# Moving the third query tile's transposes to VectorE, and the value products behind the next step's second score tile

## The chip, the cores and the metric

The kernel runs on 1 core of one Trainium2 chip. The metric is the device time of one execution in microseconds (us); the median of three runs is given. TensorE (PE) does the matrix products, VectorE (DVE), ScalarE (ACT) and GpSimd (POOL) the elementwise work, SyncE (SP) issues nearly all transfers. SBUF is the memory on the core, PSUM the eight banks that PE writes.

## What is computed

One transformer layer over 8 sequences of 512 tokens, width 128, all in 32-bit floats. What matters here is the attention of 16 heads of size 64:

```python
q, k, v = jnp.einsum('bsx,xAnh->Abnsh', input, w)
a = jnp.einsum('bnqh,bnkh->bnqk', q, k) * h ** (-0.5)
...
a = a + relative_causal(pos_scores)
mask = jnp.tril(jnp.ones((s, s), dtype=bool))
a = jax.nn.softmax(jnp.where(mask, a, NEG_INF), axis=-1)
o = jnp.einsum('bnqk,bnkh->bqnh', a, v).reshape(b, s, n * h)
...
x = x + ga * _L0_attn_ref(h, ...)
h = _layernorm(x, axis=-1) * (1 + cb) + sb
x = x + gb * _L0_ffn_ref(h, ...)
```

The second half (`_L0_ffn_ref`) routes each token to one of 16 experts with 256 places each and applies a two-layer network.

## The kernel before, in words

**Steps.** The attention runs in 64 steps j = 8 b + a: b is the sequence ("batch"), a the pair of heads. A step has eight score tiles k = 0 to 7: the first head's four query tiles of 128 rows, then the second head's, each in the order 3, 2, 1, 0 (`ORDER`). Since the mask is causal, query tile q needs only 128 (q + 1) keys, so the tiles are 512, 384, 256 and 128 columns wide. `par = a % 2` picks one of two probability buffers `prob`.

**One score tile** goes through four engines. PE multiplies queries and keys in split form (`scores`: `qhi khi`, `qhi klo`, `qlo khi`) into one of two banks. DVE adds the mask, negates and takes the row maximum (`srow`, `nmax`). ACT takes the exponential with the row sum (`exps`, into `prob`). After a head's four tiles DVE takes reciprocals (`recip`) and POOL multiplies them in (`divide`, tile 3 first).

**The order is written out by hand.** Each engine has its own `step(...)` that walks k = 0 to 7 and puts other work behind certain tiles; semaphores (`s[...]`) tie the engines together. On PE, in step j: with tile 4 the next pair's first query projection (`project_q`, before the tile), with tile 5 its key projection (`project_k`), with tile 1 a value projection (`project_v`), with tile 2 the output projection of step j - 2 (`project_out`), and at the end, behind tile 7, the value products of step j - 1 (`weighted`) and the second query projection. Tile 0 of a step waits for `kl`: DVE's `low_k` must have written `klo`, the low half of the first head's keys. DVE does that at the end of its own step, behind tiles 6 and 7, when ACT has evicted the keys (`evac_k`, behind tile 5).

**Probabilities have to be transposed** before the value products. Of each head's ten 128x128 blocks (1 + 2 + 3 + 4, `prob` is 1280 columns wide):

- query tiles 0 to 2, six blocks, are transposed by PE in two groups of three (`PAIRED`), behind tiles 0, 1, 2 and 4 of the next step (`TURN`), and evicted to `pt` by ACT (`evac_pt`), the last group between tiles 4 and 5.
- query tile 3 (`TOP`) is transposed by DVE in blocks of 32x32 into `quads` (`transpose_top`; the first head behind tile 6 of the same step, the second behind tile 2 of the next). For that, ACT writes the exponentials of tile 3 through a permuting view. Four transfers per head (`move_quads`, each 32 partitions of `quads` to 128 of `top`) put the blocks in place.

**Work once per batch** stands between the tiles of certain steps: layer norms, turning the residual, logits, gating, choice and places of the routing (`after_attention`, `before_attention` on DVE; `root`, `normed1`, `normed2`, `modulate` on POOL; `turn_a`, `turn_x`, `logits_t`, `turn_l`, `places` on PE). On PE they use the bank `xtb`, which is also `prb[1]`, the bank of the second query projection and of the value projection.

## Time and profile before

| | us |
|---|---|
| median of three runs | 861.07 (860.95 to 861.83) |
| the profiled execution, its own time | 860.82 |
| its span, first to last instruction | 858.9 |
| PE busy | 808.2 (94%) |
| DVE busy | 673.6 (78%) |
| ACT busy | 738.6 (86%) |
| POOL busy | 587.6 (68%) |

The granted clock of PE was 0.999 of full speed. The attention takes about nine tenths of the span, the experts the rest (from about 780 us). In the profile, a row of the timeline gives the start in us, the duration, the engine, the line of the kernel, the operation and what it writes and reads; "[idle before <-releaser]" tells how long the engine stood still ahead of it and which engine's instruction ended that. A product of PE is recorded with its whole passage through the array, so its record overlaps the next one's; how long PE is taken up is the difference of two starts. Products with 64 columns of weights in 32 bits are recorded twice (x12 are 6 instructions).

### The profile page before, as it was taken

To read this page: it belongs to the slowest core of one execution; us is meant where nothing else is said; L and a number is where in the kernel's file an instruction comes from. 1 tells how busy PE (TensorE), PEld (TensorE's weight loads), DVE (VectorE), ACT (ScalarE), POOL (GpSimd) and SP (SyncE) were. 2 spreads that over 40 slices of the span, in tenths; PEclk is the share of its full clock that TensorE was granted. 3 is DMA by queue.
4 is the path that set the end of the run, shared out by engine and by line. 5 is a ranking of instruction groups with operands and counts; after the bars stand their busy time and mean duration, and the time that the engine had idled before them with its cause. 6 is when DMAs were issued, how large, how long until landed. Compare 5 with 4: busy or idle time off the path is not lost.

```text
span 858.9 us, 18796 instructions
## 1 busy us (share of the span) xinstructions
PE 808.2 (94%) x5783; PEld 663.4 (77%) x5783; DVE 673.6 (78%) x2051; ACT 738.6 (86%) x1948; POOL 587.6 (68%) x863
## 2 busy tenths in 40 slices
PE   8999999999999999999999999999999999989997
PEld 5778787777877777777787777787777777767986
DVE  6788887888779777887789777887788777977565
ACT  6889989998899988998899989989899898875663
POOL 5865576776687776776687776777677658573355
PEclk9999999999999999999999999999999999999999
DMA  8133234442233422222222222221222212225861
GB/s 290 47 85 113 56 113 131 123 115 59 58 80 86 112 52 55 56 70 68 53 47 61 67 50 54 59 64 43 62 58 55 57 41 63 60 71 192 295 212 41
DMA packets 99652, 74.56 MB, mean 87 GB/s; under 512 B 11958, under 2 KB 91687, under 8 KB 99296
## 3 DMA queue, kind: packets, MB, share of 16 engines
q1 hardware_dynamic: 96192, 67.15, 29.1%
q0 software_dynamic: 3072, 5.94, 2.0%
q8 instruction: 47, 0.77, 0.4%
q14 instruction: 53, 0.43, 0.2%
q10 hardware_dynamic: 288, 0.26, 0.1%
HBM read 25.93 MB, written 16.82 MB: 50 GB/s over the span
## 4 chain that ended last, share of the span: by engine, by line
PE 77%; ACT 15%; DVE 3%; issue 3%; DMA 1%; SPq 1%; POOL 1%; POOLq 0%; DVEq 0%; ACTq 0%
PE bank L1082 20%; PE bank L1040 12%; PE bank L1113 9%; ACT prob L785 9%; PE bank L1095 9%; PE bank L1119 6%; PE bank L1062 5%; PE bank L1128 5%; PE bank L1395 3%; ACT pt L792 3%; PE bank L1370 2%; PE bank L1079 2%; SPq L340 1%; DVE srow L1525 1%; DMA raw<-in_wall 1%
## 5 line engine op out<-in xcount | busy, mean ns | idle before, releaser
L785 ACT ACTIVATE prob<-srow,nmax 128x512 f32<-128x512 f32 (+3 forms) x512 | 349.6, 686 | 56.9 <-DVE nmax L1525 53.2
L586 POOL TENSOR_SCALAR prob<-prob,rsum 128x512 f32<-128x512 f32 x508 | 261.4, 533 | 156.5 <-DVE rsum L1545 151.3
L1525 DVE CUSTOM_DVE_ANT_0 srow<-bank,consts 128x512 f32<-128x512 f32 (+3 forms) x512 | 246.7, 482 | 42.2 <-issue 31.9
L579 POOL TENSOR_TENSOR qlo<-qx,qhi 128x384 fp32r<-128x384 f32 x127 | 128.6, 1013 | 28.1 <-ACT qhi L748 28.1
L1082 PE MATMUL bank<-khi,qhi 128*128 128x512 f32 (+2 forms) x384 | 141.4, 368 | 1.0 <-issue 0.7
L1082 PE MATMUL bank<-khi,qlo 128*128 128x512 f32 (+2 forms) x384 | 129.9, 338 | 0.0
L1082 PE MATMUL bank<-klo,qhi 128*128 128x512 f32 (+2 forms) x384 | 129.4, 337 | 0.0
L1557 DVE SCALAR_TENSOR_TENSOR klo<-bank,khi 64x512 fp32r<-64x512 f32 x128 | 88.0, 687 | 50.3 <-ACT kx L743 48.3
L1113 PE MATMUL bank<-pt,v 128*64 128x384 f32 x756 | 95.5, 388 | 32.9 <-ACT pt L792 31.9
L1095 PE MATMUL bank<-consts,prob 128*128 128x128 f32 x776 | 125.9, 272 | 0.0
L1550 DVE SCALAR_TENSOR_TENSOR qx<-bank,qbias,consts 128x512 f32<-128x512 f32 x128 | 95.9, 750 | 34.6 <-PE bank L1040 32.1
L792 ACT ACTIVATE pt<-bank 128x384 f32<-128x384 f32 x252 | 119.4, 474 | 0.0
L1095 PEld LDWEIGHTS bank<-consts,prob 128*128 128x128 f32 x776 | 97.3, 140 | 20.6 <-issue 0.6
L1113 PEld LDWEIGHTS bank<-pt,v 128*64 128x64 f32 x756 | 48.8, 136 | 76.9 <-ACT pt L792 44.2
L785 ACT ACTIVATION_READ_ACCUMULATOR prob<-srow,nmax 128x1 f32 x512 | 99.5, 194 | 0.0
L1082 PEld LDWEIGHTS bank<-khi,qhi 128*128 128x128 f32 x384 | 72.3, 188 | 17.4 <-issue 5.6
L1040 PE MATMUL bank<-hhi,whi 128*128 128x512 f32 x177 | 82.6, 467 | 2.0 <-ACT row L810 1.6
L1082 PEld LDWEIGHTS bank<-klo,qhi 128*128 128x128 f32 x384 | 72.7, 189 | 9.8
L742 ACT ACTIVATE khi<-bank 64x512 fp32r<-64x512 f32 x128 | 75.2, 588 | 2.5 <-PE bank L1005 0.9
L748 ACT ACTIVATE qhi<-qx 128x384 fp32r<-128x384 f32 x128 | 66.6, 520 | 11.5 <-DVE qx L1550 11.0
L1082 PEld LDWEIGHTS bank<-khi,qlo 128*128 128x128 f32 x384 | 72.2, 188 | 5.3
L1040 PE MATMUL bank<-hlo,whi 128*128 128x512 f32 x177 | 69.9, 395 | 0.0
(275 smaller groups left out, 1613.7 us busy)
## 6 DMA issues: line engine op xcount, KB each, us to landing
top<-raw SPq DMA_DIRECT2D x252, 64.0 KB, 2.1
top<-wmod SPq DMA_DIRECT2D x252, 64.0 KB
xbuf<-fill SPq DMA_DIRECT2D x32, 192.5 KB, 3.0
x<-xbuf SPq DMA_DIRECT2D x13, 385.0 KB
raw<-in_w SPq DMA_DIRECT2D x16, 256.0 KB
prob<-in_w SPq DMA_DIRECT2D x16, 256.0 KB
h2T<-in_xt SPq DMA_DIRECT2D x8, 256.0 KB, 3.0
out<-row SPq DMA_DIRECT2D x8, 256.0 KB, 2.6
```

The source lines that it names most:

```text
L579: gp.tensor_tensor(qlo[:, h, :], qx[:, h, P:S], qhi[:, h, :], ALU.subtract).then_inc(s["ql"], 1)
L586: end = gp.tensor_scalar(part, part, rsum[:, par, 4 * h + q:4 * h + q + 1], 1.0, ALU.mult, ALU.mult)
L742: act.activation(khi[0:HD, h, :], source[h * HD:(h + 1) * HD, :], ACT.Copy, scale=C_QKV)
L785: act.activation(there, here, ACT.Exp, bias=nmax[:, par, k:k + 1], scale=-1.0, accum_out=sums[:, par, 4 * h + q:4 * h + q + 1]).then_inc(s ...
L792: act.activation(pt[:, h, LOFF[g]:LOFF[g] + 3 * P], trb[i % 2][:, 0:3 * P], ACT.Copy)\
L1040: last = pe.matmul(out, w[:, a, cols], h, start=(i == 0), stop=(i == 2))
L1082: last = pe.matmul(out, a[:, h, (q - 1) * P:q * P], b[:, h, 0:P * (q + 1)], start=(i == 0), stop=(i == 2))
L1095: last = pe.transpose(out[:, n * P:(n + 1) * P], prob[:, par, h, QOFF[q] + k * P:QOFF[q] + (k + 1) * P], ident)
L1113: pe.matmul(otb[h * HD:(h + 1) * HD, k * P:TOP * P], v[:, g, k, at + h * HD:at + (h + 1) * HD], pt[:, h, LOFF[k]:LOFF[k] + (TOP - k) * P], ...
L1525: dve.tensor_tensor_reduce(out=srow[:, k % 4, 0:w], in0=scb[k % 2][:, 0:w], in1=mask[:, S - w:S], scale=-1.0, scalar=BIG, op0=ALU.add, op1 ...
L1550: dve.scalar_tensor_tensor(qx[:, h, :], prb[h][:, :], qbias[:, h, a:a + 1], qtab, ALU.add, ALU.mult).then_inc(s["qe"], 1)
L1557: dve.scalar_tensor_tensor(klo[0:HD, h, :], source[h * HD:(h + 1) * HD, :], C_QKV, khi[0:HD, h, :], ALU.mult, ALU.subtract).then_inc(s["kl ...
```

## The change

Query tile 2 joins tile 3 on the way over DVE: seven blocks (896 columns, `HIGH`) are transposed in one instruction per head, into one buffer `quads` for both heads. From there they go to memory (`moved`), and four transfers read them back into `top`, 32 partitions each. PE keeps three blocks per head (`FIRST`), in one group, behind tiles 2 and 4. ACT evicts two groups of `pt` instead of four, behind tiles 2 and 4, and writes the exponentials without the permuting view. `divide` releases the transpose after tile 2 instead of tile 3 (`nt`).

The value products of step j - 2 stand behind tile 1 of step j, instead of those of step j - 1 behind tile 7; their eviction (`evac_o`) follows them on ACT, `low_o` is behind tile 2 of DVE instead of tile 1. The output projection goes from tile 2 to tile 4. The second head's DVE transpose goes from behind tile 2 to behind tile 1. The batch work's bank `xtb` becomes `trb[1]`, which the transposes no longer use; some of its waits are written ahead of the operation instead of behind it, and `turn_a` goes from tile 5 to 6, `residual` from tile 3 to 5.

```diff
-ROFF = [None, 0, 384, 640]
-TOP = QT - 1
-PAIRED = [[(0, 0), (1, 0), (2, 0)], [(1, 1), (2, 1), (2, 2)]]
-LOFF = [0, 384, 640]
+LOW = 2
+FIRST = [(0, 0), (1, 0), (1, 1)]
+LOFF = [0, 2 * P]
 QUAD = 32
 PW = 1280
+HIGH = PW - QOFF[LOW]
+NT = HIGH // P
...
-TURN = [0, 1, 2, 4]
+TURN = [2, 4]
...
-        xtb = prb[1]
+        xtb = trb[1]
+        lastb = prb[1]
...
             def move_quads(j, par, h):
 
                 sp.wait_ge(s["tq"], 2 * j + h + 1)
+                wait(sp, f"got{h}", 64 * j)
+                sp.dma_start(moved[h], quads[:, :]).then_inc(s["put"], 16)
+                sp.wait_ge(s["put"], 16 * (2 * j + h + 1))
                 wait(sp, "pv", j - 1 + h)
-                for i in range(4):
-                    sp.dma_start(top_of(par, h)[:, i * P:(i + 1) * P], quads[h][i * QUAD:(i + 1) * QUAD, :])\
-                        .then_inc(s[f"got{h}"], 16)
+                for c in range(4):
+                    sp.dma_start(top_of(par, h)[c * QUAD:(c + 1) * QUAD, :].rearrange("k (i w) -> k i w", i=4),
+                                 moved[h].rearrange("(i k) (c w) -> c k i w", i=4, c=4)[c]).then_inc(s[f"got{h}"], 16)
...
-                for q in (TOP, 2, 1, 0):
+                for q in ORDER:
...
-                    if q == TOP:
+                    if q == LOW:
...
-                there, here = prob[:, par, h, QOFF[q]:QOFF[q] + P * (q + 1)], srow[:, k % 4, 0:P * (q + 1)]
-                if q == TOP and j < NJ - 1:
-                    there = there.rearrange("p (n c k) -> p n c k", n=QT, c=4)
-                    here = here.rearrange("p (n k c) -> p n c k", n=QT, c=4)
-                act.activation(there, here, ACT.Exp, bias=nmax[:, par, k:k + 1], scale=-1.0,
...
             def evac_pt(j, i):
 
-                act.wait_ge(s["tr"], 4 * j + i + 1)
-                h, g = divmod(i, 2)
-                act.activation(pt[:, h, LOFF[g]:LOFF[g] + 3 * P], trb[i % 2][:, 0:3 * P], ACT.Copy)\
-                    .then_inc(s["evB"], 1)
+                act.wait_ge(s["tr"], 2 * j + i + 1)
+                act.activation(pt[:, i, :], trb[0][:, 0:3 * P], ACT.Copy).then_inc(s["evB"], 1)
...
-                    if before and k in (0, 5):
-                        evac_pt(j - 1, 3 * k // 5)
                     exps(j, par, k)
+                    if k == 1 and not (first and a < 2):
+                        evac_o(j - 2)
                     if not before:
                         first_step(k)
                     if first and a == 1:
                         second_step(k)
                     if before and k == 1 and not (last and V_OF[a][0]):
                         evac_v(j + 4, prb[1], *V_OF[a][1:])
-                    if before and k in (2, 3):
-                        evac_pt(j - 1, k - 1)
+                    if before and k in (2, 4):
+                        evac_pt(j - 1, k // 4)
...
-            def transposes(j, par, h, g):
-                i = 2 * h + g
-                if i >= 2:
-                    pe.wait_ge(s["evB"], 4 * j + i - 1)
-                transpose_group(trb[i % 2], j, par, h, g)
-
-            def weighted(j, a, par, ve):
-
-                pe.wait_ge(s["evB"], 4 * (j + 1))
+            def transposes(j, par, h):
+
+                if j == 0 and h == 0:
+                    pe.wait_ge(s["vd"], 2)
+                if h:
+                    pe.wait_ge(s["evB"], 2 * j + 1)
+                transpose_group(trb[0], j, par, h, 0, FIRST)
+
+            def weighted(j, par, ve):
+
+                a = j % PAIRS
+                pe.wait_ge(s["evB"], 2 * (j + 1))
                 pe.wait_ge(s["ve"], ve)
                 wait(pe, "ol", j)
                 g, at = a // 4, a % 4 * P
-                for k in range(TOP):
+                for k in range(LOW):
                     for h in range(2):
-                        pe.matmul(otb[h * HD:(h + 1) * HD, k * P:TOP * P], v[:, g, k, at + h * HD:at + (h + 1) * HD],
-                                  pt[:, h, LOFF[k]:LOFF[k] + (TOP - k) * P], start=(k == 0), stop=False)
-                pe.wait_ge(s["got0"], 64 * (j + 1))
-                pe.wait_ge(s["got1"], 64 * (j + 1))
+                        pe.matmul(otb[h * HD:(h + 1) * HD, k * P:LOW * P], v[:, g, k, at + h * HD:at + (h + 1) * HD],
+                                  pt[:, h, LOFF[k]:LOFF[k] + (LOW - k) * P], start=(k == 0), stop=False)
+                for h in range(2):
+                    pe.wait_ge(s[f"got{h}"], 64 * (j + 1))
                 for k in range(QT):
                     for h in range(2):
-                        last = pe.matmul(otb[h * HD:(h + 1) * HD, TOP * P:S].rearrange("p (i w) -> p i w", w=QUAD),
-                                         v[:, g, k, at + h * HD:at + (h + 1) * HD],
-                                         top_of(par, h).rearrange("p (i n w) -> p n i w", i=4, n=QT)[:, k, :, :],
-                                         start=False, stop=(k == TOP))
+                        blocks = top_of(par, h).rearrange("p (i n w) -> p n i w", i=4, n=NT)
+                        if k <= LOW:
+                            last = pe.matmul(otb[h * HD:(h + 1) * HD, LOW * P:S].rearrange("p (n i w) -> p n i w", n=2, i=4),
+                                             v[:, g, k, at + h * HD:at + (h + 1) * HD], blocks[:, k:k + 4:3, :, :],
+                                             start=False, stop=False)
+                        else:
+                            last = pe.matmul(otb[h * HD:(h + 1) * HD, k * P:S].rearrange("p (i w) -> p i w", i=4),
+                                             v[:, g, k, at + h * HD:at + (h + 1) * HD], blocks[:, NT - 1, :, :],
+                                             start=False, stop=True)
                 last.then_inc(s["pv"], 1)
...
+                    if k == 1 and not (first and a < 2):
+                        weighted(j - 2, par, 8 * ((j - 2) // 8) + 4 * ((j - 2) % 8 // 4) + 4)
                     if before and k in TURN:
-                        transposes(j - 1, 1 - par, *divmod(TURN.index(k), 2))
+                        transposes(j - 1, 1 - par, TURN.index(k))
...
-                    if k == 2 and not (first and a < 2):
+                    if k == 4 and not (first and a < 2):
...
-                    if k == 7 and before:
-                        weighted(j - 1, (a - 1) % PAIRS, 1 - par, 8 * b + 4 * ((a - 1) // 4) + 4)
+                    if k == 7 and not after:
+                        weighted(j - 1, 1 - par, 8 * B)
...
             def transpose_top(j, par, h):
 
                 dve.wait_ge(s["nt"], 2 * j + h + 1)
-                wait(dve, f"got{h}", 64 * j)
-                dve.transpose(quads[h].rearrange("p (c n w) -> p n c w", c=4, n=QT),
-                              prob[:, par, h, QOFF[TOP]:PW].rearrange("p (n c k) -> p n c k", n=QT, c=4))\
+                wait(dve, "put", 16 * (2 * j + h))
+                dve.transpose(quads[:, :].rearrange("p (c n w) -> p n c w", c=4, n=NT),
+                              prob[:, par, h, QOFF[LOW]:PW].rearrange("p (n c k) -> p n c k", n=NT, c=4))\
                     .then_inc(s["tq"], 1)
...
-                    if before and k == 2:
+                    if before and k == 1:
...
-                    if k == 1 and not (first and a < 2):
+                    if k == 2 and not (first and a < 2):
```

**On PE**, from the end of one step to the third tile of the next (bank0 and bank1 hold scores, bank6 the value products, bank7 the output projection, bank5 the second query projection and the value projection, bank2 and bank3 transposes). Before:

```order
L1079 MATMUL bank1<-kx,qx 128x128
L1113 MATMUL bank6<-pt,v 64x384 x2
L1113 MATMUL bank6<-pt,v 64x256 x2
L1113 MATMUL bank6<-pt,v 64x128 x2
L1119 MATMUL bank6<-top,v 64x128 x8
L1040 MATMUL bank5<-hhi,whi 128x512
L1040 MATMUL bank5<-hlo,whi 128x512
L1040 MATMUL bank5<-hhi,wlo 128x512
L1082 MATMUL bank0<-khi,qhi 128x512
L1082 MATMUL bank0<-klo,qhi 128x512
L1082 MATMUL bank0<-khi,qlo 128x512
L1095 MATMUL bank2<-consts,prob 128x128 x3
```

Now, beginning with the same second query projection:

```order
L1044 MATMUL bank5<-hhi,wlo 128x512
L1086 MATMUL bank0<-khi,qhi 128x512
L1086 MATMUL bank0<-klo,qhi 128x512
L1086 MATMUL bank0<-khi,qlo 128x512
L1086 MATMUL bank1<-khi,qhi 128x384
L1086 MATMUL bank1<-klo,qhi 128x384
L1086 MATMUL bank1<-khi,qlo 128x384
L1118 MATMUL bank6<-pt,v 64x256 x2
L1118 MATMUL bank6<-pt,v 64x128 x2
L1126 MATMUL bank6<-top,v 64x256 x6
L1130 MATMUL bank6<-top,v 64x128 x2
L1066 MATMUL bank5<-wvhi,vhi 128x512
```

The value products left the place between tile 7 and the second query projection and stand between tile 1 and the value projection; the two groups of transposes behind tiles 0 and 1 are gone.

**On DVE**, from tile 6 of a step to tile 2 of the next (srow are score tiles, klo the keys' low halves, of the first head, then of the second, qx the queries' eviction; the small `rsm` rows are routing). Before:

```order
L1525 ISA srow,nmax<-bank0,consts 128x256 [waits s_sc,s_ex,s_consts,s_dch]
L1525 ISA nmax 128x1
L1533 STREAM_TRANSPOSE raw<-prob 128x4x4x32 [waits s_got0,s_nt]
L1668 TENSOR_TENSOR rsm<-rsm 128x4
L1669 SCALAR_TENSOR_TENSOR sidx<-rsm 128x4 [waits s_dch]
L1525 ISA srow,nmax<-bank1,consts 128x128 [waits s_ex,s_sc,s_consts]
L1525 ISA nmax 128x1
L1557 SCALAR_TENSOR_TENSOR klo<-bank4,khi 64x512 [waits s_ke]
```

Now, the same place and the beginning of the next step:

```order
L1543 STREAM_TRANSPOSE quads<-prob 128x7x4x32 [waits s_put,s_nt]
L1679 TENSOR_TENSOR rsm<-rsm 128x4
L1680 SCALAR_TENSOR_TENSOR sidx<-rsm 128x4 [waits s_dch]
L1535 ISA srow,nmax<-bank1,consts 128x128 [waits s_ex,s_sc,s_consts]
L1535 ISA nmax 128x1
L1567 SCALAR_TENSOR_TENSOR klo<-bank4,khi 64x512 [waits s_ke]
L1555 RECIPROCAL rsum<-sums 128x4 [waits s_ex]
L1560 SCALAR_TENSOR_TENSOR qx<-bank5,qbias,consts 128x512 [waits s_qp]
L1535 ISA srow,nmax<-bank0,consts 128x512 [waits s_ex,s_sc,s_consts]
L1535 ISA nmax 128x1
L1535 ISA srow,nmax<-bank1,consts 128x384 [waits s_ex,s_sc,s_consts]
L1535 ISA nmax 128x1
```

The first head's transpose stays between tile 6 and the keys, with seven blocks instead of four, and waits for `put` (the write to memory) instead of `got`; the second head's now follows directly on tile 1.

**On SP**, one step's transfers for both heads. Before:

```order
L340 DMA top<-raw 128x1x128 [waits s_pv,s_tq]
L340 DMA top<-raw 128x1x128 x3
L340 DMA top<-wmod 128x1x128 [waits s_pv,s_tq]
L340 DMA top<-wmod 128x1x128 x3
L303 DMA raw<-in_w1 128x512
```

Now:

```order
L344 DMA moved<-quads 128x896 [waits s_got0,s_tq]
L348 DMA top<-moved 32x4x224 [waits s_pv,s_put]
L348 DMA top<-moved 32x4x224 x3
L344 DMA moved<-quads 128x896 [waits s_got1,s_tq]
L348 DMA top<-moved 32x4x224 [waits s_pv,s_put]
L348 DMA top<-moved 32x4x224 x3
```

Per head there is one transfer more, and SP waits for it (`s_put`) before it issues the four reads.

## Rows read from the trace of the kernel before

**Rows 1.** Windows view, 300 to 400 us: busy us and (instructions) of each engine:

```profile
core 0: us, PE busy (x) PEld busy (x) DVE busy (x) ACT busy (x) POOL busy (x), PEclk, DMA share, GB/s
...
300.00:400.00 100.00, 95.28 (x675) 78.31 (x674) 81.44 (x252) 91.02 (x241) 72.66 (x108) 1.00 0.24 59
```

**Rows 2.** Timeline of PE: value products of the same step of two batches:

```profile
344.57 1.51 PE L1113 MATMUL bank<-pt,v 128*64 128x384 f32 x12
...
439.45 1.52 PE L1113 MATMUL bank<-pt,v 128*64 128x384 f32 x12
```

**Rows 3.** Timeline of PE, step 39, an ordinary one:

```profile
477.44 0.39 PE L1082 MATMUL bank<-khi,qhi 128*128 128x512 f32 x1
...
478.14 0.49 PE L1095 MATMUL bank<-consts,prob 128*128 128x128 f32 x3
478.39 0.42 PE L1082 MATMUL bank<-khi,qhi 128*128 128x384 f32 x1
478.65 0.34 PE L1082 MATMUL bank<-klo,qhi 128*128 128x384 f32 x1
...
484.92 0.39 PE L1079 MATMUL bank<-kx,qx 128*128 128x128 f32 x2
485.81 1.51 PE L1113 MATMUL bank<-pt,v 128*64 128x384 f32 x12 [0.50 <-ACT pt L792]
...
488.13 0.50 PE L1040 MATMUL bank<-hhi,whi 128*128 128x512 f32 x1
...
488.94 0.39 PE L1082 MATMUL bank<-khi,qhi 128*128 128x512 f32 x1
```

**Rows 4.** Timeline of DVE, step 39, tile 6 to the keys:

```profile
485.22 0.42 DVE L1525 CUSTOM_DVE_ANT_0 srow<-bank,consts 128x256 f32<-128x256 f32 x1 [0.48 <-issue]
...
485.57 0.71 DVE L1533 STREAM_TRANSPOSE raw<-prob 128x512 f32<-128x512 f32 x1
486.20 0.25 DVE L1525 CUSTOM_DVE_ANT_0 srow<-bank,consts 128x128 f32<-128x128 f32 x1
...
487.42 0.68 DVE L1557 SCALAR_TENSOR_TENSOR klo<-bank,khi 64x512 fp32r<-64x512 f32 x1 [0.96 <-ACT kx L743]
```

**Rows 5.** Timeline of DVE, step 37, behind the routing work:

```profile
464.88 0.29 DVE L1525 CUSTOM_DVE_ANT_0 srow<-bank,consts 128x128 f32<-128x128 f32 x1
...
465.10 0.68 DVE L1557 SCALAR_TENSOR_TENSOR klo<-bank,khi 64x512 fp32r<-64x512 f32 x1
```

**Rows 6.** Timeline of PE: the first product of steps 36, 37 and 38:

```profile
442.58 0.39 PE L1082 MATMUL bank<-khi,qhi 128*128 128x512 f32 x1
...
454.05 0.44 PE L1082 MATMUL bank<-khi,qhi 128*128 128x512 f32 x1
...
465.88 0.47 PE L1082 MATMUL bank<-khi,qhi 128*128 128x512 f32 x1
```

**Rows 7.** Groups by form of DVE, 250 to 650 us: busy us, mean ns:

```profile
L1525 DVE CUSTOM_DVE_ANT_0 srow<-bank,consts 128x512 f32<-128x512 f32 x68 | 46.9, 689 | 3.0 <-PE bank L1082 0.9
...
L1525 DVE CUSTOM_DVE_ANT_0 srow<-bank,consts 128x256 f32<-128x256 f32 x67 | 28.4, 424 | 9.9 <-issue 8.4
...
L1533 DVE STREAM_TRANSPOSE wmod<-prob 128x512 f32<-128x512 f32 x34 | 24.0, 706 | 0.0
```

**Rows 8.** Groups by form of ACT, 250 to 650 us, exponentials of query tile 3:

```profile
L785 ACT ACTIVATE prob<-srow,nmax 128x512 f32<-128x512 f32 x67 | 82.7, 1234 | 20.9 <-DVE nmax L1525 19.8 <-issue 0.6
```

**Rows 9.** The same group in the last step, 760 to 772 us:

```profile
L785 ACT ACTIVATE prob<-srow,nmax 128x512 f32<-128x512 f32 x2 | 1.4, 720 | 0.2 <-DVE nmax L1525 0.2
```

**Rows 10.** Timeline of POOL, the root of a layer norm:

```profile
428.24 1.04 POOL L444 TENSOR_TENSOR rstd<-vare,mhalf 128x4 f32<-128x4 f32 x1
```

**Rows 11.** Timeline of SP, step 39: four issues for one head:

```profile
482.30 2.49 SPq L340 DMA_DIRECT2D top<-wmod  x4
```

**Rows 12.** DMA view: issues, KB each, median us from issue to landing:

```profile
top<-raw SPq DMA_DIRECT2D x252, 64.0 KB, 2.1
...
out<-row SPq DMA_DIRECT2D x8, 256.0 KB, 2.6
...
qx<-in_iota SPq DMA_DIRECT2D x1, 384.0 KB, 4.3
```

77 lines of the change are left out of this document (40 added, 37 removed), and 2 rows, old and new, of the table names.

## The prediction

> **What bounds the kernel now.** I read the busy shares first, then one ordinary step on TensorE (PE) and on VectorE (DVE), tile by tile. PE is busy 95.28 us of 100, DVE 81.44, ScalarE (ACT) 91.02 [rows 1]. A batch of eight steps takes 439.45 - 344.57 = 94.88 us [rows 2], 11.86 a step; an ordinary one (j = 39) takes 488.94 - 477.44 = 11.50 [rows 3]. I write Sk for score tile k and count time from PE's start of S0. PE has issued S6 at 484.92, 7.48 us in; it waits 0.50 for the last eviction to `pt`; the value products take 488.13 - 485.81 = 2.32 and the second query projection 0.81; then the next S0 starts [rows 3].
>
> What else releases the next S0? `scores` waits for `kl`, the low half of the next pair's keys, which DVE writes behind S6, a transpose and S7. S6 starts on DVE 0.30 after PE has issued it, the transpose 0.35 later, S7 0.63 later [rows 4]. The key subtraction can start 0.22 behind S7 when its input is there, lasts 0.68 (465.10), and PE goes on 0.10 after its end: 465.78, S0 at 465.88 [rows 5, 6]. So this **second loop** is 7.48 + 0.30 + 0.35 + 0.63 + 0.22 + 0.68 + 0.10 = 9.76 us today, 1.74 under the step of 11.50. It is hidden, because value products and projection (3.13 us) stand on PE just there. Only where DVE does routing work does it show, as in the step that ends at 465.88.
>
> **The change part by part.** *PE, transposes.* Two of four groups of three go. A group takes 478.39 - 478.14 = 0.25, not the 0.49 of its record, whose end overlaps the next. Two are 0.49. Behind transposes a score product is 0.08 to 0.09 longer (0.42 against the next one's 0.34); S1 and S5 lose that. Together 0.66 [rows 3].
>
> *PE, value products.* 14 become 12, over the same 2560 columns. The bounds are 2.32 x 12/14 = 1.99, if instructions count, and 2.32, if columns do; by columns less two overheads I take 2.27. The time stays, the **place** moves: from behind S7 to behind the next step's S1. The output projection goes from tile 2 to tile 4, still ahead of S6. So PE has issued S6 at 7.48 - 0.66 + 2.27 = 9.09.
>
> *DVE.* Both transposes grow from 512 to 896 columns. A score tile costs 689 ns at 512 columns and 424 at 256, 1.04 ns a column; a transpose of 512 is 706 [rows 7]. 384 more columns are 0.40 at that slope and 0.53 in proportion; I take 0.42. The first head's stands between S6 and the keys. The second head's moves ahead of a key subtraction in tile 1, where DVE then waits some 0.8 us for S2 behind PE's value products: free.
>
> The Trainium skill, Vector Engine (DVE) Microarchitecture Reference, section 3.8 (the reshape front-end), says that the 32x32 transpose is pipelined to sustain one element per cycle and lane. With a fixed part, as the score tiles show, that is the 0.40; by proportion a batch would be 0.9 us longer. No row here has another width.
>
> *The second loop after.* 9.09 + 0.30 + 0.35 + (0.63 + 0.42) + 0.22 + 0.68 + 0.10 = **11.79 us**. PE's own work sums to 9.09 + 0.14 (S7) + 0.81 = 10.04, so PE idles about 1.7 us a step ahead of S0. The loop that was hidden takes over: +0.29 on an ordinary step, although PE has less to do.
>
> *ACT.* Exponentials of tile 3 lose the permuting view: 1234 ns to the 720 that the last step shows without it [rows 8, 9]. Two evictions to `pt` go, and the 0.50 of PE's wait. Today the keys' input reaches DVE at 487.42, 9.98 in [rows 4]. S4 stands 0.92 later (2.27 - 0.66 and less a projection of about 0.7 that moves behind it), the exponential is 0.51 shorter, DVE reaches S4 some 0.2 later than PE: 10.6, while DVE is free for the keys at 11.0. So ACT's gain, near 1.8 us a step, is covered by DVE; alone, ACT would allow a step of 10.6 + 0.68 + 0.10 = 11.4.
>
> *Steps with batch work.* DVE's small work in tiles 5 to 7 lived in those 1.74 us of slack; now it adds in full. Step 4 of a batch: 454.05 - 442.58 = 11.47 [rows 6], with gating and choice on DVE just ahead of the keys; S6 comes 1.61 later and the transpose adds 0.42: 13.5. Step 5: 465.88 - 454.05 = 11.83, plus 2.03: 13.85. Step 3 has a copy of logits more: 12.05. Step 2: on GpSimd (POOL) the root, 1.04 and a smaller part of 0.3 [rows 10], stands between a division of 2.05 and the queries' low half of 1.0; the division's release comes at about 8.75, so 8.75 + 2.05 + 1.4 + 1.0 = 13.2, with the hand-over 13.4. Step 0: the transpose is now released by the division's second tile instead of its first, 12.15. Step 1: its four transposes and the wait for them fall into PE's idle time, 11.85. Steps 6 and 7: 11.79. Sum 100.4 against 94.9: **+5.5 a batch**.
>
> *DMA and SyncE (SP).* SP now sends the quads to memory, waits for that, then issues four reads. Four issues take 2.49 [rows 11]. The write of 448 KB has no row; the nearest are 64 KB in 2.1 us, 256 KB (to memory) in 2.6, 384 KB (from memory) in 4.3 [rows 12]. Along the first two it is 3.1, scaled from the third 4.7; I take 3.1, since the 256 KB goes the same way. SP's loop is 2 x (3.1 + 0.1 + 2.5) = 11.4, just under 11.79. The second head's transpose wants `put` at 2.1; the write issued at 10.9 - 11.8 = -0.9 lands at 2.3, and DVE can stand till about 3.1. That head's reads are issued until 10.6 and land near 12.6; the value products want them at 13.7. In eight steps SP also fills a buffer (four issues) and in two it spreads modulation rows: there its loop is 13.9, and I charge 3 us in all. The DMA engines are busy 0.24 of the time [rows 1] and don't bound.
>
> The Trainium skill, DMA: Bandwidth & Descriptors, section "Anatomy of one DMA", gives 2.0 us fixed plus bytes over 436 GB/s, an estimate of 3.05 us for this write; SP's loop would be 11.3 and the total the same. It also warns that the receipt from HBM can make the wait surprisingly long, which is rival (b).
>
> *Sum*, against the profiled execution (span 858.9, its time 860.8; the median of the runs is 861.07, so nothing is to be shifted): six middle batches 6 x 5.5 = 33; the last batch, without the next one's work, 4.5; the first batch 3 (an estimate, half of a full one, as two steps have no value products yet); the fills 3; the tail 2, since two sets of value products stand in the last step and the second waits for its reads. 860.8 + 45.5 = **906 us**.
>
> **The rivals.** (a) *Faster:* DVE's tail does not hold S0. Were the keys there when PE has finished, a step would be PE's 10.04 plus batch work, with DVE's own total as the next limit: 0.8144 x 11.86 = 9.66 busy, plus 0.84 is 10.5. With 10.6, 62 x (11.86 - 10.6) = 78 us less, 783. For it: PE and ACT both lose work. Against it: it decides at 1.0 us from the issue of S6 to S0, and the rows give 2.7. A form between, with ACT's 11.4 in ordinary steps and the batch work half covered, gives 861 to 884.
>
> (b) *SP's two trips become the bound.* It decides at a landing of 3.3 us in ordinary steps and of 3.7 on the average step of 12.55. At 4.0 SP's loop is 13.2 and the total 861 + 62 x 1.34 = 944; at 4.7 it is 14.6 and 1031. For it: the 384 KB row; against it: the 256 KB row.
>
> (c) *Same mechanism, other sizes.* With the value products at 1.99 an ordinary step is 11.51 and the total about 888; with the transpose in proportion and the products at 2.32, 11.95 and 916; with POOL's and DVE's batch work a third dearer, 925.
>
> (d) *It does not do what it says.* The order of instructions shows the products behind S1 and both transposes at 896 columns, so only the price is open.
>
> **How the numbers follow.** Forecast 906, with (c) a range of 884 to 930: 0.70. (b): 0.13, 930 to 1031. The in-between of (a), 861 to 884: 0.10. (a) proper: 0.05. Nothing to be measured: 0.02. The range 875 to 950 leaves about 0.2 out. A difference of 0.2% is about what a measurement of this kernel can tell from none. Faster 0.05, same 0.03, slower 0.92.
>
> **What would show it.** Right: PE's idle time lies ahead of the first product of S0, ended by DVE's `klo`, some 1.7 us in nearly every step; the `pt` wait is gone; ordinary steps of 11.8, routing steps of 13.5 and more; exponentials of tile 3 at 720 ns; transposes of 1.1 us. Wrong: PE waiting at the value products for a DMA, or transposes waiting for `put` (then (b)), or no wait at S0 (then (a)).

## The result and the profile after

| | before | after |
|---|---|---|
| time, median (range) | 861.01 us (860.60 to 861.83, 4 runs) | 933.84 us (930.69 to 940.14, 4 runs) |
| ratio to before | | 1.0858 (95%: 1.0825 to 1.0892) |
| span of the profiled execution | 858.9 us | 929.7 us |
| PE, DVE, ACT, POOL busy | 808.2, 673.6, 738.6, 587.6 us | 795.4, 698.5, 649.5, 585.7 us |

Slower by 8.6%. The sign and the mechanism were those of the prediction, and the time lies in its range (875 to 950), 28 us above its 906. It lies outside the 884 to 930 that carried most of the prediction's chance, and in the interval that was priced for rival (b), whose mechanism did not come. The windows view of the changed kernel in the stretch of [rows 1] (busy us and instructions of each engine, granted clock, DMA share):

```profile
core 0: us, PE busy (x) PEld busy (x) DVE busy (x) ACT busy (x) POOL busy (x), PEclk, DMA share, GB/s
300.00:400.00 100.00, 85.42 (x548) 66.22 (x545) 77.55 (x228) 73.73 (x208) 68.02 (x102) 0.98 0.53 169
```

No engine is as busy as PE was: 85.42 instead of 95.28. All of them wait, so a loop across engines sets the time. The waits view names the instruction that closes it (us in total, times, longest):

```profile
PE bank L1086 <- DVE klo L1567: 80.9, 40, 2.7
PE bank L1086 <- POOL qlo L587: 33.2, 22, 3.0
DVE quads L1543 <- DMA moved<-quads: 9.2, 6, 2.4
```

L1086 is the score product; it waited 62 times for DVE or POOL, in 64 steps. No wait for `pt` is left ahead of the value products. The third line is the rival of the two trips through memory: six transposes in the whole run. Now one ordinary step on PE, to hold against [rows 3]:

```profile
521.94 0.47 PE L1086 MATMUL bank<-khi,qhi 128*128 128x512 f32 x1 [1.55 <-DVE klo L1567]
...
523.33 0.87 PE L1118 MATMUL bank<-pt,v 128*64 128x256 f32 x8
...
525.64 0.50 PE L1066 MATMUL bank<-wvhi,vhi 128*128 128x512 f32 x1
...
528.05 0.39 PE L1086 MATMUL bank<-khi,qhi 128*128 128x512 f32 x1
...
530.99 0.28 PE L1086 MATMUL bank<-khi,qhi 128*128 128x256 f32 x1
...
531.35 0.39 PE L1083 MATMUL bank<-kx,qx 128*128 128x128 f32 x2
...
532.04 0.40 PE L1044 MATMUL bank<-hhi,wlo 128*128 128x512 f32 x1
533.99 0.47 PE L1086 MATMUL bank<-khi,qhi 128*128 128x512 f32 x1 [1.55 <-DVE klo L1567]
```

The value products stand from 523.33 to 525.64, behind tile 1: 2.31 us. PE has issued S6 at 531.35, 9.41 in. It is through with its own work at about 532.3 and starts the next S0 at 533.99: a step of 12.05. DVE meanwhile, to hold against [rows 4]:

```profile
531.64 0.42 DVE L1535 CUSTOM_DVE_ANT_0 srow<-bank,consts 128x256 f32<-128x256 f32 x1 [0.48 <-issue]
531.99 0.08 DVE L1535 DVE_READ_ACCUMULATOR2_ANT nmax<- 128x1 f32 x1
531.99 1.11 DVE L1543 STREAM_TRANSPOSE quads<-prob 128x896 f32<-128x896 f32 x1
533.02 0.25 DVE L1535 CUSTOM_DVE_ANT_0 srow<-bank,consts 128x128 f32<-128x128 f32 x1
533.21 0.08 DVE L1535 DVE_READ_ACCUMULATOR2_ANT nmax<- 128x1 f32 x1
533.21 0.68 DVE L1567 SCALAR_TENSOR_TENSOR klo<-bank,khi 64x512 fp32r<-64x512 f32 x1
```

The tail behind S6 is 0.29 + 0.35 + 1.03 + 0.19 + 0.68 + 0.10 = 2.64; the prediction had 2.70.

One row the prediction had nothing for. It is the start of step 37, whose S0 comes behind the longest idle time of its batch:

```profile
495.01 0.56 PE L1086 MATMUL bank<-khi,qhi 128*128 128x512 f32 x1 [2.60 <-DVE klo L1567]
495.37 0.63 PE L1086 MATMUL bank<-klo,qhi 128*128 128x512 f32 x1
495.79 0.63 PE L1086 MATMUL bank<-khi,qlo 128*128 128x512 f32 x1
...
502.68 0.39 PE L1086 MATMUL bank<-khi,qhi 128*128 128x512 f32 x1
```

The second and third product start 0.42 apart; in the full-speed step the same products start 0.23 apart. That is PE at the lower of its two clocks (1.2 instead of 2.4 GHz). S0 to S4 takes 7.67 here against 6.11 at 521.94: 1.56 us lost. In the kernel before, the granted clock was 1.00 through the whole attention; here it is 0.98 in the middle and 0.91 in the first 60 us.

### The profile page after: what moved, and what is told of

Read it like the earlier page. It is cut to its first block and busy times, and to the rows that moved or that the text cites. A ratio compares the mean times of both kernels' runs of the same rounds, so it can differ in the third digit from the quotient of the medians.

```text
span 929.7 us, 17619 instructions
## 1 busy us (share of the span) xinstructions
PE 795.4 (86%) x5153; PEld 622.6 (67%) x5153; DVE 698.5 (75%) x2051; ACT 649.5 (70%) x1822; POOL 585.7 (63%) x863
## 5 line engine op out<-in xcount | busy, mean ns | idle before, releaser
L789 ACT ACTIVATE prob<-srow,nmax 128x512 f32<-128x512 f32 (+3 forms) x512 | 285.3, 558 | 153.0 <-DVE nmax L1535 149.9
L1086 PE MATMUL bank<-khi,qhi 128*128 128x512 f32 (+2 forms) x384 | 140.3, 365 | 115.2 <-DVE klo L1567 80.9
L1086 PEld LDWEIGHTS bank<-khi,qhi 128*128 128x128 f32 x384 | 73.7, 192 | 156.1 <-POOL qlo L587 89.2
L1543 DVE STREAM_TRANSPOSE quads<-prob 128x896 f32<-128x896 f32 x126 | 139.5, 1107 | 11.4 <-DMA moved<-quads 9.2
L1086 PE MATMUL bank<-khi,qlo 128*128 128x512 f32 (+2 forms) x384 | 134.7, 351 | 0.0
L1086 PE MATMUL bank<-klo,qhi 128*128 128x512 f32 (+2 forms) x384 | 134.0, 349 | 0.0
L789 ACT ACTIVATION_READ_ACCUMULATOR prob<-srow,nmax 128x1 f32 x512 | 96.7, 189 | 0.0
L1126 PE MATMUL bank<-top,v 128*64 128x256 f32 x756 | 95.0, 387 | 0.4 <-DMA top<-moved 0.4
L1086 PEld LDWEIGHTS bank<-klo,qhi 128*128 128x128 f32 x384 | 74.4, 194 | 13.2
L1086 PEld LDWEIGHTS bank<-khi,qlo 128*128 128x128 f32 x384 | 75.0, 195 | 5.9
L807 ACT ACTIVATE ohi<-bank 128x512 fp32r<-128x512 f32 x63 | 37.6, 597 | 52.5 <-PE bank L1130 48.3
L1044 PE MATMUL bank<-hhi,wlo 128*128 128x512 f32 x177 | 70.0, 395 | 0.0
L1126 PEld LDWEIGHTS bank<-top,v 128*64 128x64 f32 x756 | 54.3, 143 | 20.0 <-issue 2.3
```

The lines of the kernel that those rows point to most:

```text
L789: act.activation(prob[:, par, h, QOFF[q]:QOFF[q] + P * (q + 1)], srow[:, k % 4, 0:P * (q + 1)], ACT.Exp, bias=nmax[:, par, k:k + 1], scale ...
L1044: last = pe.matmul(out, w[:, a, cols], h, start=(i == 0), stop=(i == 2))
L1086: last = pe.matmul(out, a[:, h, (q - 1) * P:q * P], b[:, h, 0:P * (q + 1)], start=(i == 0), stop=(i == 2))
L1126: last = pe.matmul(otb[h * HD:(h + 1) * HD, LOW * P:S].rearrange("p (n i w) -> p n i w", n=2, i=4), v[:, g, k, at + h * HD:at + (h + 1) * ...
L1543: dve.transpose(quads[:, :].rearrange("p (c n w) -> p n c w", c=4, n=NT), prob[:, par, h, QOFF[LOW]:PW].rearrange("p (n c k) -> p n c k", ...
```

## The experiments

The theory to be tested (A): the value products, moved ahead of S6, make PE's way to S6 longer, and the tail on DVE then holds the next S0. Rivals: (B) DVE's larger transposes are the cause, wherever the products stand; (C) the two trips through memory; and, new, (K) the idle time itself costs, through the granted clock. All times are medians, the clock is that of the traced execution; the kernel before was run beside each.

| run | edit (on the changed kernel, if nothing else is said) | us | ratio to before, 95% | clock |
|---|---|---|---|---|
| e1 | products behind tile 7, first try | 1093.6 | 1.2641 to 1.2706 | 0.918 |
| e2 | keys ahead of the first head's transpose | 992.4 | 1.1467 to 1.1527 | 0.962 |
| e3 | klo product last in S0 | 923.1 | 1.0596 to 1.0742 | 0.958 |
| e4 | four products of ones ahead of S0 | 921.3 | 1.0658 to 1.0730 | 0.989 |
| e5 | e3 and e4 | 895.4 | 1.0374 to 1.0418 | 0.994 |
| e6 | products behind tile 7, second try | 883.9 | 1.0248 to 1.0287 | 0.997 |
| e7 | e2 with two buffers of quads | 932.3 | 1.0782 to 1.0853 | 0.965 |
| e8 | permuting exponentials back | 956.3 | 1.1030 to 1.1149 | 0.946 |
| e9 | e6, two orders mended | 852.5 | 0.9888 to 0.9923 | 0.992 |
| e10 | e9, products behind tile 3 | 1000.5 | 1.1596 to 1.1635 | 0.971 |
| e11 | e10 and e4's edit | 990.9 | 1.1469 to 1.1534 | 0.984 |

### e4 and e3: the clock, and what stands behind the tail

e4 gives PE something to do in the idle time:

```diff
+                if not first:
+                    pe.wait_ge(s["evB"], 2 * (j - 1))
+                    idle_wide(4, trb[0])
                 for k in range(8):
```

> The changed kernel with four products of ones on ones (bf16, 512 columns, 0.22 us each) ahead of S0 in every step from the second batch on, into a free bank: PE works in some 0.9 us of its idle time, and nothing is waited for anew. Theory K (idle times of 2.5 to 2.7 us ahead of S0 let the granted clock fall to the 1.2 GHz level, and the steps behind them pay): the steps a = 5 of a batch go from 14.9 to about 13.4, ordinary ones stay at 12.05, the mean granted clock from 0.97 to over 0.98, 918 to 926 us in total. Rival (the clock falls for another reason and costs no time of itself): no change, or a little slower where the idle time was under 0.9 us, 933 to 938.

921.34 us, as theory K expected, and the steps too. PE ahead of step 37 (its fill, then S0), and one row of the windows view:

```profile
485.18 1.04 PE L968 MATMUL bank<-ones 128*128 128x512 bf16 x4
487.94 0.47 PE L1086 MATMUL bank<-khi,qhi 128*128 128x512 f32 x1 [1.72 <-issue]
488.24 0.40 PE L1086 MATMUL bank<-klo,qhi 128*128 128x512 f32 x1
488.48 0.40 PE L1086 MATMUL bank<-khi,qlo 128*128 128x512 f32 x1
```

```profile
400.00:500.00 100.00, 92.95 (x593) 69.40 (x593) 78.98 (x232) 74.71 (x212) 69.02 (x103) 1.00 0.50 161
```

The second and third product start 0.24 apart again. Step 37 takes 13.32 (487.94 to 501.26) instead of 14.88, ordinary ones stay at 12.05, and five middle batches take 727.01 - 222.99 = 504.0 us, 100.8 each, instead of 102.3. No work was taken away, so e4 wins its 12.5 us of the loss of 73 through the clock. Not all of it is the fill's: of the 11.8 us between the two traces 3.2 lie in the first batch, which has no fill (106.5 us in one, 103.3 in the other). There the clock fell less often by itself. What idle time it takes is not settled: of the three waits of 2.4 to 2.6 us ahead of S0 in the batch that holds step 37, only the one above is followed by slow products.

e3 leaves the tail alone and takes PE's work from behind it:

```diff
-                    for i, (a, b) in enumerate(((qhi, khi), (qhi, klo), (qlo, khi))):
+                    late = k == 0 and j > 0
+                    for i, (a, b) in enumerate(((qhi, khi), (qlo, khi), (qhi, klo)) if late else
+                                               ((qhi, khi), (qhi, klo), (qlo, khi))):
+                        if late and i == 2:
+                            pe.wait_ge(s["kl"], 2 * j + 1)
```

> The changed kernel with the three products of S0 in another order: khi-qhi, khi-qlo, and klo-qhi last, the wait for `kl` ahead of the third alone. The tail is as long as before, but less of PE's work stands behind its end. Theory A: the two products ahead of the wait (0.23 to 0.3 us each) run in the idle time, ordinary steps lose 0.45: 11.6 instead of 12.05, 900 to 908 us in total; the idle time splits and grows no longer, so the steps at the lower clock may go too, another 5 to 10 us. Theory D: no change, 932 to 936.

923.1 us: the ordinary step came out at 11.60 (410.82 to 422.42), as expected, but the total missed by 15 us, in the other direction than the bonus I had hoped for. The S0 of a step behind the routing work:

```profile
499.07 0.51 PE L1092 MATMUL bank<-khi,qhi 128*128 128x512 f32 x1 [1.08 <-POOL qlo L587]
499.41 0.39 PE L1092 MATMUL bank<-khi,qlo 128*128 128x512 f32 x1
500.44 0.79 PE L1092 MATMUL bank<-klo,qhi 128*128 128x512 f32 x1 [0.64 <-DVE klo L1573]
501.04 0.52 PE L1092 MATMUL bank<-khi,qhi 128*128 128x384 f32 x1
501.36 0.52 PE L1092 MATMUL bank<-klo,qhi 128*128 128x384 f32 x1
```

Two waits, 1.08 and 0.64, with two products between them, and then products of 384 columns 0.32 apart where they are 0.17 apart at full speed. In three steps of each batch part of the first half ran so; S0 to S4 took 8.59 us here. Middle batches took 102.4 us, no less than before the edit: the clock took back all that the order gave there, and e3's gain lies in the first two batches. e5, both edits, is the test of that reading.

> Both edits on the changed kernel: klo-qhi last in S0 (as in e3) and four products of ones ahead of S0 (as in e4). In e3 three steps of a batch (a = 3, 5, 6) run S0 to S4 in 7.6 to 8.8 us instead of 6.1 to 6.9, with products of 512 columns 0.42 apart instead of 0.23; that takes back 4.9 us a batch of what the order gains. Theory K (idle time ahead of the products lets the clock fall, and filling it prevents that): batches of 97 to 98 us, mean clock over 0.985, 890 to 902 us in total. Rival (the clock falls whatever PE does in the idle time): as e3, 915 to 926.

895.4 us, in the middle of what theory K expected; its middle batches take 98.3 (theory K had 97 to 98). A window of it shows the clock back at 1.00:

```profile
300.00:400.00 100.00, 95.01 (x603) 70.64 (x602) 80.48 (x238) 75.90 (x215) 69.83 (x104) 1.00 0.55 173
```

The two edits are worth 11 and 12.5 us alone and 38 together. And theory A stands in e3: 0.45 a step, through nothing but PE's work behind DVE's last instruction.

### e2 and e7: taking the transpose out of the tail

```diff
                     scores(j, par, k)
-                    if after and k == 6:
-                        transpose_top(j, par, 0)
...
                 if after:
                     evac_q(j + 1, (a + 1) % PAIRS, 1)
+                    transpose_top(j, par, 0)
```

> The changed kernel with DVE's transpose of the first head moved from behind tile 6 to the end of the step, behind the key subtraction, the reciprocal and the second query eviction; nothing else. Theory A: the transpose's 1.03 us lie in the tail that holds S0, but the keys' high half is there only at 532.73 in the step whose subtraction now starts at 533.21, and GpSimd's low half of the queries ends at 533.47, so the gain stops at 0.4: ordinary steps 11.65 instead of 12.05, 905 to 912 us in total, with the wait ahead of S0 ended by GpSimd's qlo or DVE's klo alike. Theory D (PE is held by something that the tail doesn't set): no change, 932 to 936. Theory C: no change or slower, since the first head's trip starts 2 us later.

992.4 us. Theory C alone had said slower, by the later start of the first head's trip, but without a size; A's 905 to 912 was far off. The waits name the cause (DVE and SP, around the start of a step):

```profile
DVE quads L1543 <- DMA moved<-quads: 101.4, 63, 3.1
```

```profile
431.31 0.34 SPq L344 DMA_DIRECT2D moved<-quads  x1
434.12 1.77 SPq L348 DMA_DIRECT2D top<-moved  x4
```

```profile
434.20 1.11 DVE L1543 STREAM_TRANSPOSE quads<-prob 128x896 f32<-128x896 f32 x1 [1.62 <-DMA moved<-quads]
```

There is one buffer of quads for two heads. The first head's transpose now ends at 431.3; its write starts at 431.31 and is done at 434.12, and only then may the second head's transpose start, with the keys of the second head and S2 queued behind it on DVE. In the changed kernel the first head's write had a step's end and two score tiles as cover. So the place between S6 and the keys, which holds S0, also buys the trip its time. e7 gives each head a buffer:

```diff
-        quads = sb("quads", [P, HIGH])
+        quads = sb("quads", [P, 2, HIGH])
...
-                wait(dve, "put", 16 * (2 * j + h))
+                wait(dve, "put", 16 * (2 * j + h - 1))
```

> e2's order (keys ahead of the first head's transpose) with a buffer of quads for each head, so that the second head's transpose waits no longer for the first head's write; the room comes from score rows of 1280 columns instead of 2048. In e2 DVE stood 101 us in 63 waits for that write, 1.6 us in each step. Theory C2 (e2's loss is that wait, and nothing else): the waits go, ordinary steps 11.6 to 11.7, 900 to 920 us in total instead of 992. Rival (the later start of the first trip costs by itself: SyncE's queue or the value products wait for its reads): 950 to 992.

932.3 us, 60.1 less than e2, which had lost 58.6 to the changed kernel; no wait of `quads` for the write is left, so e2's cause is shown. My 900 to 920 was missed, though. The order itself gained little, with ordinary steps of 11.85, where the end of the keys' way on ACT takes over:

```profile
532.90 0.68 DVE L1567 SCALAR_TENSOR_TENSOR klo<-bank,khi 64x512 fp32r<-64x512 f32 x1 [0.71 <-ACT kx L751]
```

That is the third loop of the prediction ("alone, ACT would allow 11.4"); as far as e7 shows it sits 0.2 under DVE's, not 0.4. Some of the rest is the clock (0.965), and some is the rival of that expectation: the value products waited 11 times for the reads of `top`, 16.6 us in all and up to 3.7 at once, where the changed kernel has one such wait of 0.4.

### e8: what the shorter exponentials were worth

> The changed kernel with the permuting view of the kernel before put back on the exponentials of tile 3, two a step, 1234 us/1000 each instead of 720 ns: that is 1.03 us more of ACT a step. What it computes differs in this: the columns of tile 3's weights stand in another order than the value products read them. Theory E (the shorter exponentials are covered by DVE's tail, as forecast, with little to spare): in the step whose key subtraction starts at 533.21 the keys' high half is ready at 532.73 and GpSimd's qlo at 533.47; half a microsecond later both just hold S0: ordinary steps 12.1 to 12.3, 936 to 948 us in total. Rival (ACT bounds the step already): 1.0 a step, 990 or more.

Groups by form, 250 to 650 us, and two starts of S0 in this run:

```profile
L793 ACT ACTIVATE prob<-srow,nmax 128x512 f32<-128x512 f32 x60 | 74.9, 1248 | 42.1 <-DVE nmax L1538 41.8
```

```profile
432.13 0.47 PE L1089 MATMUL bank<-khi,qhi 128*128 128x512 f32 x1 [1.55 <-DVE klo L1570]
...
444.16 0.47 PE L1089 MATMUL bank<-khi,qhi 128*128 128x512 f32 x1 [1.55 <-DVE klo L1570]
```

1248 ns against 724 in the changed kernel, and the ordinary step is 12.03, where it was 12.05: one microsecond of ACT a step is fully covered, as forecast. Yet the total is 956.3, 22 us more. It is in steps next to batch work: the one from 444.16 took 12.78 instead of 12.27, and in two or three more a batch the clock fell (step from 417.11: 15.02 instead of 12.05, mean clock 0.946). A longer idle time is not enough to explain that: one of these steps starts behind 2.3 us of it instead of 1.8, but another behind the same 2.5 to 2.7 as in the changed kernel, where its products were fast. Why the clock fell there stays open.

### e1, e6, e9: the products back behind tile 7

This undoes the place, and what the place needs goes with it; the transposes, the trips and the shorter exponentials stay. `pt` is there twice, the output projection takes pair j-3, and the work behind the attention comes half a step to a step later.

```diff
-                    if k == 1 and not (first and a < 2):
+                    if k == 7 and after and not (first and a < 2):
                         weighted(j - 2, ...)
```

> The change with one part undone: the value products of pair j-2 go back behind tile 7 of step j, as in the kernel before (tiles 2 and 3 still come from the DVE transposes and through memory, two steps late). What that needs goes with it: `pt` twice, the output projection of pair j-3 behind tile 2, the batch work behind the attention half a step to a step later. Theory A (the moved products lengthen PE's way from S0 to S6, and DVE's tail behind S6, the keys at its end, then holds the next S0): S0 to S6 9.05 us falls by the 2.31 of the products to 6.75, the tail of 2.6 to 3.0 then ends at about 9.7, PE's own work of 10.5 bounds an ordinary step: 10.5 to 10.9 instead of 12.05, and no idle time ahead of S0; in total 835 to 860 us. Theory B (the larger DVE transposes and what DVE has to do are the cause, wherever the products stand): within 1% of the changed kernel, 925 to 935. Theory C (SyncE's two trips through memory bound the step): ordinary steps of 11.5 to 12, in total 890 to 925.

1093.6 us, far from all three. In e1 the value products of pairs 3 and 7 of a batch read value tiles that the next batch's had already replaced; that takes no time away. What cost is in its waits: DVE stood for ACT's `ohi` behind S0 (93 us in 62 waits), SP could not write the first head's quads while it waited to read the second head's (DVE's transposes waited 60 us for the write), PE stood 123 us in 60 waits that DVE's `klo` ended, and the clock was 0.918. An experiment that was to move one thing made two new queues, and shows nothing on A. e6 mends these:

> The value products of pair j-2 behind tile 7 of step j, mended where e1 made new waits: e1's DVE stood 1.5 us a step for ACT's `ohi` behind S0 and its first head's trip stood behind the second head's wait for the value products. Here ACT's `ohi` comes ahead of the exponentials, `olo` behind S2, SyncE sends the first head's quads before it waits for the value products to read the second head's, and the value tiles of the next batch are written one step later. Theory A (only the place of the products makes the tail hold S0): S0 to S6 about 6.8 us, the tail ends at about 9.8, PE's own work 10.5 bounds: ordinary steps 10.5 to 11.0, little idle time ahead of S0, 820 to 855 us in total. Theory B (DVE's larger transposes): 905 or more. Theory C (the two trips: transposes wait for the buffer that the trip before has not left): ordinary steps 11.3 to 12.5 with waits of `quads` for the write in most steps, 860 to 930.

883.9 us, above A's 820 to 855 and in C's range (860 to 930), with ordinary steps of 11.52, in C's range too. But C's sign is missing: no transpose waits for the write. The waits of S0 for the keys are gone, as A has it. What holds now is S4, for the row maximum of S2, that is for the bank:

```profile
419.10 0.47 PE L1098 MATMUL bank<-khi,qhi 128*128 128x512 f32 x1 [0.60 <-DVE nmax L1551]
```

```profile
417.39 1.10 DVE L1559 STREAM_TRANSPOSE quads<-prob 128x896 f32<-128x896 f32 x1
418.52 0.42 DVE L1551 CUSTOM_DVE_ANT_0 srow<-bank,consts 128x256 f32<-128x256 f32 x1
```

The second head's transpose stands ahead of S2 on DVE. That was free as long as 2.3 us of value products stood ahead of S2 on PE. e9 puts it behind `olo`, and spreads POOL's normalisation over two steps:

```diff
-                        low_k(j, 1)
-                        transpose_top(j - 1, 1 - par, 1)
+                        low_k(j, 1)
+                    if before and k == 2:
+                        transpose_top(j - 1, 1 - par, 1)
```

> e6 with two orders changed. DVE: the second head's transpose goes from ahead of S2 to behind `olo` (S2, olo, transpose, S3), since in e6 PE's S4 waited 0.6 us a step for the row maximum of S2, that is for the bank that S2 left late; GpSimd: the second normalisation of a batch moves from step 3 to step 4 and the modulation from step 4 to step 5, since in e6 the division of step 3 stood behind 3.14 us of it and DVE's transpose 2.25 behind the division. Theory A (with the products behind tile 7 PE's own work is the bound, and only the late S2 held it): ordinary steps 10.9 to 11.0 instead of 11.52, step 3 of a batch 1.2 shorter, 838 to 855 us in total, less than the kernel before. Theory C (the later second trip makes the first head's transpose wait for the buffer: the write starts 1.1 us later, lands 2.8 later, 1 us ahead of the next transpose): some steps gain nothing, 860 to 880.

**852.5 us, 0.9888 to 0.9923 of the kernel before.** With the products behind tile 7, and with the orders that e6 and e9 brought with them, the other parts of the change are a gain of 1%. How much of it those orders are, no run shows. The window of [rows 1] and two S0s in a row:

```profile
300.00:400.00 100.00, 95.81 (x608) 72.97 (x607) 87.76 (x260) 77.40 (x230) 73.31 (x109) 1.00 0.54 174
```

```profile
377.85 0.39 PE L1098 MATMUL bank<-khi,qhi 128*128 128x512 f32 x1
...
385.36 0.39 PE L1095 MATMUL bank<-kx,qx 128*128 128x128 f32 x2
...
388.78 0.39 PE L1098 MATMUL bank<-khi,qhi 128*128 128x512 f32 x1
```

S6 is issued 7.51 in, as before the change (7.48), the keys are done at 387.89, and S0 starts at 388.78 without a wait: a step of 10.93, where before it was 11.50 and after 12.05. PE is the bound again, at 95.81. The transposes are as large as in the changed kernel (1106 ns), so B falls.

### e10 and e11: the same kernel, the products further up

```diff
-                    if k == 7 and after and not (first and a < 2):
+                    if k == 3 and after and not (first and a < 2):
```

> e9 with one number changed: the value products of pair j-2 stand behind tile 3 of step j instead of behind tile 7. Every instruction, every buffer and the order of all other work stay as in e9 (852 us). In e9 PE issues S6 7.15 us behind S0 and DVE ends the keys' subtraction 2.9 behind that, so that S0 finds them. Theory A (the place of the products ahead of S6 is what costs): S6 at 9.5, S0 held by DVE's klo again with 1.3 to 1.7 us idle ahead of it, ordinary steps 12.0 to 12.4, 915 to 945 us in total. Rival (e9's gain over the changed kernel comes from the other orders that went with it: SyncE's, the second half of the batch work, `pt` twice): 852 to 880 us.

One number of the kernel changed, and 148 us more: 1000.5. The rival falls, and so does my size for A. The rows of an ordinary step:

```profile
445.86 0.47 PE L1098 MATMUL bank<-khi,qhi 128*128 128x512 f32 x1 [1.55 <-DVE klo L1583]
...
450.05 0.87 PE L1130 MATMUL bank<-pt,v 128*64 128x256 f32 x8 [1.11 <-DVE olo L1589]
...
456.47 0.39 PE L1095 MATMUL bank<-kx,qx 128*128 128x128 f32 x2
...
459.11 0.47 PE L1098 MATMUL bank<-khi,qhi 128*128 128x512 f32 x1 [1.55 <-DVE klo L1583]
```

S6 is issued at 10.61 instead of 7.51: the products, and 1.11 of waiting for `olo` of the pair before, which must leave the bank that they write. I had not looked at that wait; behind tile 7 it is long over. The tail is 459.11 - 456.47 = 2.64, the same as in the changed kernel, and the idle time ahead of S0 is 1.55, the same too. The step is their sum, 13.25. So the mechanism is A's, and the step length is PE's way to S6 plus the same tail, whether products or a wait make the way long. e10 does not size the place alone: its 1.11 us of waiting came with it.

> e10 with four products of ones ahead of S0 in every step from the second batch on, as in e4. Theory K: what e10 loses to the lower granted clock comes back, and what the place itself costs stays: mean clock over 0.985, ordinary steps as in e10, 905 to 925 us in total. Rival: no difference from e10.

990.9 us, 9.6 less than e10, with ordinary steps of 13.23 (443.27 to 456.50): the clock's share again, and the place's share stays. The clock was 0.984, just under the 0.985 expected. The total is above the 905 to 925 only because e10 is above its own.

## Why the prediction came out as it did

**The second loop.** Right. PE's way to S6 9.41 (forecast 9.09), the tail 2.64 (2.70), the step 12.05 (11.79), with 1.55 us idle ahead of S0 (about 1.7). The 0.32 on the way is small terms that all went one way: the value products take 2.31 instead of 2.27, S0 0.78 instead of 0.70 where it comes out of idle time, a gap of 0.10 ahead of the products, and the transposes between S2 and S3 0.33 where I had taken off a whole group at 0.25. e9 and e10 show that the loop is what it was said to be: same tail, way to S6 7.51, 9.41 and 10.61, steps of 10.93 (PE's own work), 12.05 and 13.25. In e9 the tail is there too, 2.53 from the issue of S6 to the end of the keys, but it ends while PE still works.

**DVE.** The transpose of 896 columns takes 1107 ns, 401 more than 512 columns [rows 7]: the slope of the score tiles gave 0.40, proportion 0.53. The Trainium skill, Vector Engine (DVE) Microarchitecture Reference, section 3.8, says that the transpose sustains one element per cycle and lane; the trace agrees, with 1.04 ns for each further column, the same as for the score tiles.

**ACT.** Right: e8 puts the exponentials back and the ordinary step doesn't move. Its size was less right: in the changed kernel the keys' input is ready at 532.96, 11.02 in, where the prediction had 10.6, so DVE covers it by 0.25 us only. What the prediction did not see is that steps beside batch work had no such cover.

**Routing steps.** Step 2 of a batch 13.36 (forecast 13.4), step 4 13.23 (13.5), step 3 12.28 (12.05), step 0 12.27 (12.15), step 1 12.13 (11.85). Steps 1 and 3 do not end with DVE's `klo`, as the forecast had it, but with POOL's `qlo`. Step 5 is the miss: 14.85 instead of 13.85. With e4's fill it is 13.31. The sum of a middle batch is 102.3 instead of 100.4, and 100.8 with the fill.

**The step that failed** is the sum, which priced PE's work at one speed. The kernel before showed a clock of 1.00 [rows 1], and ahead of S0 it hardly idled at all (0.40 us at most); its longest wait inside a step was 1.37, ahead of the value products. The prediction made idle time of 1.7 us a step, and of more in routing steps, and did not ask what PE does behind it. It had this term at nothing. e4 gives 12.5 of the 28 us back, with a fill from the second batch on.

**Where the misses lie.** From S0 to S0, before and after: the first batch 95.4 and 106.5, +11.0 where the forecast had 3; the second 94.9 and 106.8, +11.9 where it had 5.5 and 3 for the fills; five middle ones +36.8 (27.5); the last seven steps +7.7 (4.5); from the last S0 on +3.5 (2). That is 25 us over the forecast in this trace, and most of it is the clock. Twelve steps of the attention start with slow products. Against the same way at full speed (6.11 in most steps), their ways from S0 to S4 are longer by 6.0 us in the first batch, 3.2 in the second, 7.8 in the five middle ones and 3.1 in the last seven steps: 20 of the 25 us, an estimate from these rows.

In the second batch SP also fills a buffer in five steps, and all six waits of a transpose for the write (9.2 us) lie between 124 and 192 us; with the clock taken off, the forecast's 5.5 and 3 hold there. In the first batch the row to look at is its third step:

```profile
38.47 0.76 PE L1086 MATMUL bank<-khi,qhi 128*128 128x512 f32 x1 [3.05 <-POOL qlo L587]
```

S4 follows at 47.49, 9.02 later, where a full-speed step has 6.11. The next two steps have 7.73 and 7.58. The other 2 of the first batch's 8 us are longer waits than the forecast's half of a batch; no run took them apart, since e4's fill starts in the second batch.

**The rivals.** (a), the tail does not hold S0: it decided at 1.0 us, and the tail is 2.64. (b), SP's two trips: the rows of SP in the ordinary step, both heads:

```profile
521.08 0.34 SPq L344 DMA_DIRECT2D moved<-quads  x1
523.56 2.29 SPq L348 DMA_DIRECT2D top<-moved  x4
525.95 0.38 SPq L344 DMA_DIRECT2D moved<-quads  x1
528.95 1.73 SPq L348 DMA_DIRECT2D top<-moved  x4
533.13 0.34 SPq L344 DMA_DIRECT2D moved<-quads  x1
```

The first head's write had landed within 2.48 us of its issue, the second head's, issued right behind four reads, within 3.00, and SP then stood idle 2.4 us for the next quads; the decision point was 3.3. The Trainium skill, DMA: Bandwidth & Descriptors, "Anatomy of one DMA", gave an estimate of 3.05; it states its figures for transfers that GpSimd issues, and these are SP's. The second head's write comes near it, the first head's is shorter, and the surprisingly long wait that the page warns of did not show in these rows. But e2 shows how near (b) was: not through SP's loop, as the prediction had it, but through the one buffer between the trips, which decides as soon as the first transpose comes two microseconds later. (c), other sizes, is what came, through a term that it did not list.

## What to carry to other kernels

Work moved off a busy engine is not free at its new place: ask which instruction of the other engines' queues it now stands in front of, and add the tail behind that instruction; here a step was 10.93 us with the products behind tile 7 (e9), 12.05 behind tile 1 (the changed kernel) and 13.25 behind tile 3 (e10, 1.11 of it a new wait). When a forecast makes the bounding engine idle, price what it does afterwards at both speeds, not at one. And an experiment that moves a step must be read for the waits it makes before it is read for the theory: e1 and e6 said little until their own new waits were gone.

## What the chip showed that I had not expected

- In the changed kernel PE fell to the lower clock behind idle times of 2.0 to 3.1 us ahead of S0, but not behind each of them, and in e3 behind waits of 1.08 and 0.64 with two products between; products of 512 columns then start 0.42 instead of 0.23 apart, some 1.5 us lost each time.
- Four products of ones (1.04 us together) in the idle time won more than they cost: 12.5 us in e4, 9.6 in e11, 27.7 on top of e3.
- Two edits that gained 11 and 12.5 us alone gained 38 together.
- A write of 448 KB to memory was done within 2.48 us of its issue behind a pause of the queue, and within 3.00 right behind four reads; the line through the 64 and 256 KB rows had 3.1 [rows 12].
